# Starting a masked attention layer inside the last steps of the feed-forward layer before it: scores of its first batch and weight transposes interleaved with those steps

**Profile.** How to read it: one execution, slowest core, us unless ns; L and a number is a source line. 1 busy time by engine, 2 the same in 40 slices (tenths; PEclk the granted TensorE clock), 3 DMA queues, 4 the chain that set the end, 5 groups by cost and what they waited for, 6 DMA issues and landing times.

```text
span 570.1 us, 12397 instructions
## 1 busy us (share of the span) xinstructions
PE 479.2 (84%) x3906; PEld 397.3 (70%) x3906; DVE 351.3 (62%) x1258; ACT 310.1 (54%) x675; POOL 202.1 (35%) x431
## 2 busy tenths in 40 slices
PE   2448999999998899974889999999999898499980
PEld 1237677777766589963777877777777678499970
DVE  8885777778774156756577778678778433112203
ACT  2213676767767525563476666565666654246540
POOL 7240002231222223445110012543543657765550
PEclk9998999999999999996799999999999999889995
DMA  6404333243322990004454324334320120232107
GB/s 167 118 29 132 101 114 96 89 132 98 90 65 107 422 371 28 3 1 142 127 178 128 100 76 127 99 106 121 115 72 18 47 52 20 79 84 74 44 19 221
DMA packets 52267, 60.06 MB, mean 105 GB/s; under 512 B 7633, under 2 KB 43354, under 8 KB 50928
## 3 DMA queue, kind: packets, MB, share of 16 engines
q1 hardware_dynamic: 47248, 52.99, 29.7%
q0 software_dynamic: 2272, 4.24, 2.3%
q10 hardware_dynamic: 2688, 2.10, 1.2%
HBM read 30.01 MB, written 29.23 MB: 104 GB/s over the span
## 4 chain that ended last, share of the span: by engine, by line
PE 49%; DVE 5%; issue 4%; ACT 4%; DMA 4%; POOL 3%; SPq 1%; POOLq 0%; ACTq 0%; DVEq 0%
PE ps L1493 6%; PE ps L1546 6%; PE ps L1734 5%; PE ps L1724 5%; PE ps L1529 5%; PE ps L1549 5%; PE ps L1458 3%; PE ps L1460 2%; PE ps L1459 2%; ACT probs L906 2%; PE ps L1558 1%; DMA k_dram<-qk_parts 1%; DMA k_blocks<-y_dram 1%; PE ps L1785 1%; PE ps L1702 1%
## 5 line engine op out<-in xcount | busy, mean ns | idle before, releaser
L906 ACT ACTIVATE probs<-ps 128x512 f32<-128x512 f32 x256 | 147.6, 597 | 77.2 <-PE ps L1549 72.4
L1529 PE MATMUL ps<-k_blocks,q_stacks 128*128 128x256 f32 x512 | 119.8, 318 | 15.0 <-DVE row_max L1145 8.1
L1153 DVE CUSTOM_DVE_ANT_0 ps<-ps,mask_q 128x256 f32<-128x256 f32 x256 | 102.7, 452 | 38.4 <-PE ps L1529 37.5
L1549 PE MATMUL ps<-q_stacks,k_blocks 128*128 128x256 f32 x512 | 105.9, 291 | 1.7 <-DMA q_stacks<-maxT 1.6
L1145 DVE TENSOR_REDUCE row_max<-ps 128x2 f32<-128x512 f32 x128 | 84.2, 687 | 30.8 <-PE ps L1529 29.7
L1549 PEld LDWEIGHTS ps<-q_stacks,k_blocks 128*128 128x128 f32 x512 | 87.3, 190 | 21.6 <-issue 10.6
L1529 PEld LDWEIGHTS ps<-k_blocks,q_stacks 128*128 128x128 f32 x512 | 81.6, 198 | 21.5 <-DVE row_max L1145 10.8
L1493 PE MATMUL ps<-probs,v_aug 128*32 128x256 f32 x1024 | 68.5, 385 | 4.8 <-ACT probs L906 3.7
L765 POOL TENSOR_SCALAR max_split<-row_max 128x16 fp32r<-128x16 f32 x32 | 6.5, 204 | 180.7 <-DVE row_max L1145 81.3
L1546 PE MATMUL ps<-mask_k,neg_mask_eye 128*128 128x512 f32 x128 | 54.5, 426 | 0.2 <-DMA q_stacks<-maxT 0.2
L710 POOL DMA_INDIRECT y_dram<-x_ring x39 | 41.2, 1058 | 24.5 <-ACT x_ring L1004 18.5
(11 more groups left out here) (212 smaller groups left out, 821.0 us busy)
## 6 DMA issues: line engine op xcount, KB each, us to landing
slots_dram<-x_ring SPq DMA_DIRECT2D x1, 10400.0 KB, 28.8
q_stacks<-q_dram SPq DMA_DIRECT2D x32, 256.0 KB
q_dram<-qk_parts SPq DMA_DIRECT2D x16, 384.0 KB, 3.6
k_dram<-qk_parts SPq DMA_DIRECT2D x16, 384.0 KB, 3.9
k_blocks<-k_dram SPq DMA_DIRECT2D x128, 48.0 KB
x_ring<-slots_dram SPq DMA_DIRECT2D x39, 65.0 KB, 2.0
ctx_in<-ctx SPq DMA_DIRECT2D x16, 128.0 KB, 2.2
mask_in<-mask_Bx1xSxS_ik SPq DMA_DIRECT2D x8, 256.0 KB, 2.9
```

Of the source, the lines that this page charges most:

```text
L906: eng.activation(probs[:, n // HPS % 2, n % HPS, :, :].rearrange("p k q -> p (k q)"), ps[:, head_bank(BANKS_T, n)[0], :], ACT.Exp).then_in ...
L1153: last = eng.tensor_tensor_reduce(out=scored, in0=scored, in1=mask_q[1 - r][:, i, :], scale=1.0, scalar=-3.0e38, op0=ALU.add, op1=ALU.max, ...
L1529: mm = eng.matmul(ps[:, bank, i * S:(i + 1) * S], q_stack[r][:, st, i * P:(i + 1) * P], k_blocks[r][:, st, j, :], start=True, stop=True)
L1549: mm = eng.matmul(ps[:, bank, k * S:(k + 1) * S], k_blocks[r][:, st, j, k * P:(k + 1) * P], q_stack[r][:, st, :], start=(l == 0), stop=(l ...
```

**Starting point.**

- median of 3 runs: 570.29 us (570.28 to 571.74)
- the profiled execution, its own time: 571.93 us
- span of the profile: 570.1 us
- PE (TensorE matmul) busy: 479.2 us (84%)
- DVE (VectorE) busy: 351.3 us (62%)
- ACT (ScalarE) busy: 310.1 us (54%)
- POOL (GpSimd) busy: 202.1 us (35%)

**Task.**

```python
x = x + _L0_xattn_ref(_layernorm(x), ctx_1024, ctx_1024, ...)          # 16 heads of 8
x = x + _L0_ffn_ref(_layernorm(x), L0_ffn_w1, L0_ffn_conv_w, L0_ffn_conv_b, L0_ffn_w2)
x = x + _L1_xattn_ref(_layernorm(x), ctx_1024, ctx_1024, mask_Bx1xSxS2_ik1, ...)
x = x + _L1_ffn_ref(_layernorm(x), L1_ffn_router_w, L1_ffn_fc1_w, L1_ffn_fc2_w)

def _L0_ffn_ref(x, w1, conv_w, conv_b, w2):
    h = bit_linear(x, w1)                # x quantised to int8 by row, w to -1, 0, 1
    h = depthwise_conv1d(h, conv_w, conv_b)
    return bit_linear(silu(h), w2)

def _L1_xattn_ref(query, key, value, mask, Wq, bq, Wk, bk, Wv, bv, Wo, bo):
    q, k, v = split_heads(query @ Wq + bq), split_heads(key @ Wk + bk), split_heads(value @ Wv + bv)
    logits = einsum('bhqd,bhkd->bhqk', q, k) / sqrt(8) + mask * -1e9
    return (softmax(logits) @ v, heads joined) @ Wo + bo

def _L1_ffn_ref(flat, router_w, fc1_w, fc2_w):
    for e in range(8):
        out = out + w_te[:, e:e + 1] * (silu(flat @ fc1_w[e].T) @ fc2_w[e].T)
```

**Patch.** The generic body -1 of the second attention no longer exists on TensorE, VectorE and ScalarE: its work is written out piece by piece in the feed-forward's last steps. The queries and keys of batch 0 are made one step earlier, and those of batch 1 inside the last two steps. Scores of batch 0 stand between the pieces of the last two steps (on TensorE heads 0 to 2 come in the last but one, heads 3 to 5 in the last, the others behind it), and their masked maxima stand on VectorE between the residuals. The experts' transposes are cut from eight pairs of halves into sixteen halves over three PSUM banks, and begin behind the first head's scores. The batch's maxima are transposed behind head 11 as before. GpSimd's order is unchanged, and SyncE issues the mask's and context's loads of the first two batches earlier. The sums are the same.

```diff
@@ -115,7 +115,8 @@
 
         BANK_W = (0, 1)
         BANK_X = (2, 3, 4)
-        BANKS_E = ((2, 3), (5, 6))
+        BANKS_HEAD = (0, 2)
+        BANKS_E = (3, 4, 5)
         BANK_XT = 2
         BANK_Y = (3, 4)
...
         def misc_bank(l, b):
 
-            return 0 if l == 1 and isinstance(b, int) and b == -2 else BANK_M
+            if l == 1 and isinstance(b, int) and b < 0:
+                return BANKS_HEAD[b + 2]
+            return BANK_M
 
         def ffn_steps(eng, step, before):
 
 
-            for b in range(NB + 1):
+            for b in range(NB - 3):
                 if b in before:
                     before[b]()
                 step(b, b % 2)
...
-                    else:
-                        eng.wait_ge(att[0].cT_ps, NB)
+                if l == 1 and b == -2:
+                    eng.wait_ge(att[0].cT_ps, NB)
+                    context_load(eng, a, 0)
+                    mask_load(eng, a, 0)
+                    eng.wait_ge(a.k_q, 1)
+                    mask_load(eng, a, 1)
+                    eng.wait_ge(a.cT_ps, 1)
+                    context_load(eng, a, 1)
+                elif exists(b + 2) and after(b, -1 if l == 1 else -2):
+                    eng.wait_ge(a.cT_ps, b + 2)
                     context_load(eng, a, b + 2)
                     if l == 1:
-                        if after(b, -2):
-                            eng.wait_ge(a.k_q, b + 2)
+                        eng.wait_ge(a.k_q, b + 2)
                         mask_load(eng, a, b + 2)
...
-        def expert_copies(eng, e):
-            for w in range(2):
-                eng.wait_ge(fc_ps, 2 * e + w + 1)
-                at = e * EW + w * EC * P
-                eng.activation(experts[:, at:at + EC * P], ps[:, BANKS_E[e % 2][w], :], ACT.Copy).then_inc(fc_done, 1)
-            if e + 4 < E:
-                expert_load(eng, e + 4)
+        def expert_copy(eng, u):
+
+            eng.wait_ge(fc_ps, u + 1)
+            eng.activation(experts[:, u * EC * P:(u + 1) * EC * P], ps[:, BANKS_E[u % 3], :], ACT.Copy).then_inc(fc_done, 1)
+            if u % 2 == 1 and u // 2 + 4 < E:
+                expert_load(eng, u // 2 + 4)
...
-            ffn_steps(eng, step, {NB - 2: lambda: attention_scalar(eng, 1, "head"),
-                                  1: lambda: attention_scalar(eng, 0, "tail")})
+            a = att[1]
+            ffn_steps(eng, step, {1: lambda: attention_scalar(eng, 0, "tail")})
+
+            ffn_silu(eng, NB - 2, 0)
+            int_copy(NB - 4)
+            context_copy(eng, a, 0, BANKS_HEAD[0])
+            rounding(NB - 3)
+            eng.wait_ge(a.qk_ps, 1)
+            high_parts(eng, 1, BANKS_HEAD[0])
+            xT_copy(NB - 5)
+
+            ffn_silu(eng, NB - 1, 1)
+            int_copy(NB - 3)
+            rounding(NB - 2)
+            xT_copy(NB - 4)
+
+            int_copy(NB - 2)
+            rounding(NB - 1)
+            expert_copy(eng, 0)
+            context_copy(eng, a, 1, BANKS_HEAD[1])
+            xT_copy(NB - 3)
+
+            int_copy(NB - 1)
+            eng.wait_ge(a.qk_ps, 2)
+            eng.wait_ge(a.to_dram, 2 * DMA)
+            high_parts(eng, 1, BANKS_HEAD[1])
+            expert_copy(eng, 1)
+            expert_copy(eng, 2)
+            xT_copy(NB - 2)
+            expert_copy(eng, 3)
+
+            expert_copy(eng, 4)
+            value_copy(eng, 1, 0)
+            expert_copy(eng, 5)
+            mask_copy(eng, 0)
             xT_copy(NB - 1)
+            for u in range(6, 10):
+                expert_copy(eng, u)
+            max_copy(eng, 1, 0, 0)
+            for u in range(10, 2 * E):
+                expert_copy(eng, u)
...
+        def masked_max(eng, t, n):
+
+            a = att[1]
+            if n == 0:
+                hold(eng, a.k_q, t + 1)
+            hold(eng, a.s_ps, t * 16 + n + 1)
+            for i in range(NT):
+                scored = ps[:, head_bank(BANKS_S, n)[0], i * S:(i + 1) * S]
+                last = eng.tensor_tensor_reduce(
+                    out=scored, in0=scored, in1=mask_q[t % 2][:, i, :], scale=1.0, scalar=-3.0e38,
+                    op0=ALU.add, op1=ALU.max, accum_out=row_max[:, i, n:n + 1])
+            last.then_inc(a.s_max, 1)
...
-            ffn_steps(eng, step, {NB - 1: lambda: attention_vector(eng, 1, "head"),
-                                  1: lambda: attention_vector(eng, 0, "tail")})
+            ffn_steps(eng, step, {1: lambda: attention_vector(eng, 0, "tail")})
+
+            step(NB - 3, 1)
+            low_parts(eng, 1, 0, BANKS_HEAD[0])
+            step(NB - 2, 0)
+
+            keep_factors(NB - 2)
+            quant_scale(NB - 1)
+            quant_clip(NB - 1)
+            masked_max(eng, 0, 0)
+            residual(NB - 2)
+            masked_max(eng, 0, 1)
+            masked_max(eng, 0, 2)
+
+            keep_factors(NB - 1)
+            masked_max(eng, 0, 3)
+            residual(NB - 1)
+            low_parts(eng, 1, 1, BANKS_HEAD[1])
+            for n in range(4, H):
+                masked_max(eng, 0, n)
...
-        def expert_transposes(eng, e):
+        def expert_transposes(eng, u):
+
+            e, w = u // 2, u % 2
             eng.wait_ge(fc_loaded[e % 4], (e // 4 + 1) * 2 * DMA)
-            if e >= 2:
-                eng.wait_ge(fc_done, 2 * e - 2)
-            for w in range(2):
-                for c in range(EC):
-                    mm = eng.transpose(ps[:, BANKS_E[e % 2][w], c * P:(c + 1) * P],
-                                       fc_raw[e % 4][:, w, c * P:(c + 1) * P], ident[:, :])
-                mm.then_inc(fc_ps, 1)
+            if u == 0:
+                eng.wait_ge(h_act, NB)
+            elif u < 3:
+                eng.wait_ge(g_round, NB * NT)
+            else:
+                eng.wait_ge(fc_done, u - 2)
+            for c in range(EC):
+                mm = eng.transpose(ps[:, BANKS_E[u % 3], c * P:(c + 1) * P],
+                                   fc_raw[e % 4][:, w, c * P:(c + 1) * P], ident[:, :])
+            mm.then_inc(fc_ps, 1)
...
+        def scores(eng, l, b, r, n):
+
+            a = att[l]
+            st, j = n // HPS, n % HPS
+            if n % 8 == 0:
+                eng.wait_ge(a.stack[n // 8], (b + 1) * 5 * DMA)
+            bank, back = head_bank(BANKS_S, n)
+            if n >= back or after(b, 0):
+                eng.wait_ge(a.s_max, b * 16 + n - back + 1)
+            for i in range(NT):
+                mm = eng.matmul(ps[:, bank, i * S:(i + 1) * S], q_stack[r][:, st, i * P:(i + 1) * P],
+                                k_blocks[r][:, st, j, :], start=True, stop=True)
+            mm.then_inc(a.s_ps, 1)
...
-            ffn_steps(eng, step, {NB - 2: lambda: attention_tensor(eng, 1, "head"),
-                                  1: lambda: attention_tensor(eng, 0, "tail")})
+            a = att[1]
+            ffn_steps(eng, step, {1: lambda: attention_tensor(eng, 0, "tail")})
+
+            int_transposes(NB - 4)
+            ffn_hidden(eng, NB - 1, 1, 0)
+            eng.wait_ge(a.ctx_in, DMA)
+            eng.wait_ge(h_act, NB - 1)
+            context_transposes(eng, a, BANKS_HEAD[0])
+            ffn_hidden(eng, NB - 1, 1, 1)
+            eng.wait_ge(a.cT_sb, 1)
+            eng.wait_ge(ln_f0.xs, 1)
+            qk_products(eng, 1, 0, BANKS_HEAD[0])
+            output(NB - 4)
+            tokens(NB - 5)
+            act_transposes(NB - 2)
+
+            int_transposes(NB - 3)
+            output(NB - 3)
+            tokens(NB - 4)
+            act_transposes(NB - 1)
+
+            int_transposes(NB - 2)
+            scores(eng, 1, 0, 0, 0)
+            expert_transposes(eng, 0)
+            scores(eng, 1, 0, 0, 1)
+            output(NB - 2)
+            eng.wait_ge(a.ctx_in, 2 * DMA)
+            eng.wait_ge(h_act, NB)
+            context_transposes(eng, a, BANKS_HEAD[1])
+            tokens(NB - 3)
+            scores(eng, 1, 0, 0, 2)
+
+            int_transposes(NB - 1)
+            eng.wait_ge(a.cT_sb, 2)
+            eng.wait_ge(ln_f0.xs, 2)
+            qk_products(eng, 1, 1, BANKS_HEAD[1])
+            expert_transposes(eng, 1)
+            scores(eng, 1, 0, 0, 3)
+            output(NB - 1)
+            scores(eng, 1, 0, 0, 4)
+            expert_transposes(eng, 2)
+            tokens(NB - 2)
+            scores(eng, 1, 0, 0, 5)
+            expert_transposes(eng, 3)
+
+            scores(eng, 1, 0, 0, 6)
+            expert_transposes(eng, 4)
+            scores(eng, 1, 0, 0, 7)
+            eng.wait_ge(fx_new, NB)
+            value_products(eng, 1, 0)
+            expert_transposes(eng, 5)
+            scores(eng, 1, 0, 0, 8)
+            mask_transposes(eng, 0)
             tokens(NB - 1)
+            expert_transposes(eng, 6)
+            scores(eng, 1, 0, 0, 9)
+            expert_transposes(eng, 7)
+            expert_transposes(eng, 8)
+            scores(eng, 1, 0, 0, 10)
+            expert_transposes(eng, 9)
+            scores(eng, 1, 0, 0, 11)
+            eng.wait_ge(a.kT_sb, 1)
+            max_transposes(eng, 1, 0, 0)
```

(87 more changed lines are left out.)

71 lines of the change are left out of this document (24 added, 47 removed).

**Outcome.** New time over old: 0.984, so faster.

The changed kernel takes 562.11 us (median of 4 runs, 561.37 to 563.69) against 570.54 us for the kernel before (4 runs, 570.28 to 571.74): a ratio of 0.984, with a 95% interval of 0.980 to 0.987, or 8.4 us less. The profiled execution took 561.37 us with a span of 559.6 us (before 571.93 and 570.1).

A forecast was written before the change was run, and what follows sets the result against it. Body 0's start was taken as bound by batch 1's DRAM round trip and VectorE's masked maxima, with TensorE bounding what follows. Starting 9 us earlier gives 570.3 - 9.0 = 561.3 us, range 557.5 to 565.5.

The forecast's parts named there:

- From 258 to 270 us no engine is full, and the work moves into the idle time.: Between the feed-forward's last steps and body 0: TensorE busy 4.61 of 12 us, so moved work fills idle time.
- Batch 0's stack should be there near 260 us.: Feed-forward's last steps: batch 0's low parts done near 251 instead of 259.7 us, stack loaded near 260, releasing the scores.
- TensorE meets the first scores before the stack has landed, and the last residual slips by 3 us.: Feed-forward's last steps: the output product waits behind the scores, so the last residual slips 3 us, to about 270.
- The write is issued at 271 to 272 us, ends near 278, the maxima's load lands near 283.5.: Batch 1's queries and keys to DRAM: low parts at 271 to 272 instead of 281.9 us, maxima's load 10 us earlier.
- VectorE's maxima end near 284 us, and body 0 starts at 284 to 285.: Second bound before body 0: 1.05 us per head, twelve heads remaining after 271.5 us take 12.6 us; gain 9 us.
- What follows only moves.: Behind body 0's start: the rest is bound by TensorE and only moves, so the 9 us gain stays.
- The strongest way to the other side: TensorE's in-order queue stalls at the first scores; last residual slips over 13 us, ending at 573 us; slower: chance 0.04.

**Why the prediction was right.**

**The main cause.** The first body of the masked layer opens 11.2 us earlier (282.48 against 293.71 us), and the kernel gets 8.4 us shorter (562.11 against 570.54). Three paths open that body, and they had been nearly tied: the round trip of batch 1's queries and keys through DRAM, with the maxima's load queued behind it on SyncE; batch 0's sixteen masked maxima on VectorE; and the experts' transposes on TensorE, with the second loads of their buffers and the copies on ScalarE. The change moved all three by 10 to 12 us, from 41.0, 43.5 and 44.1 to 29.2, 33.0 and 34.2 us, counted from the feed-forward's last hidden product. Each is needed for the body to open that early. With the queries and keys alone put back it opened 5.5 us later and the kernel took 567.46 us (0.992 of the kernel before, where the changed kernel has 0.984); with the transposes alone put back 8.5 us later and 570.68 us, no measurable gain over the kernel before. With the scores and maxima alone put back it opened 4.3 us later and the kernel took 565.01 us; its ratio of 0.987 (0.982 to 0.993) overlaps the changed kernel's (0.980 to 0.987), so for this part the later start is seen in one trace and the loss of time isn't settled.

**"From 258 to 270 us no engine is full, and the work moves into the idle time."** Right. TensorE was busy 4.61 us of these 12 and is now busy 8.52; VectorE went from 7.58 to 9.70.

**"Batch 0's stack should be there near 260 us."** Right: the low parts were done at 251.8 us, and the first scores ran at 260.44, released by the stack's load. The loads, which had been put at some 4 us by an estimate with no row behind it, took 3.9 (256.50 to 260.40).

**"TensorE meets the first scores before the stack has landed, and the last residual slips by 3 us."** The wait came, 2.60 us, but the slip was 0.9 us (268.46 against 267.56). The steps ahead had become shorter, as batch 0's queries and keys no longer stand between two of them (TensorE waited 1.93 us for the next output product's input, where it had waited 3.34), and the residual behind the delayed output product waited 0.33 us for it. This term was mis-sized by 2.1 us, on the cautious side.

**"The write is issued at 271 to 272 us, ends near 278, the maxima's load lands near 283.5."** The write was issued at 270.27 and its successors on SyncE at 277.20. The path was right and 1.5 us faster than said; that follows from the slip. What landed last was batch 1's first keys, at 281.93 us, and not the maxima.

**"VectorE's maxima end near 284 us, and body 0 starts at 284 to 285."** The time was nearly right, its reason wrong. Four heads did fit in ahead of the low parts, and the other twelve ran from 270.16 to 282.18 us, 12.0 us where 12.6 were said. But a head doesn't cost VectorE 1.05 us:

```profile
278.57 0.43 DVE L1212 CUSTOM_DVE_ANT_0 ps<-ps,mask_q 128x256 f32<-128x256 f32 x1 [0.23 <-PE ps L1597]
278.92 0.14 DVE L1212 DVE_READ_ACCUMULATOR2_ANT row_max<- 128x1 f32 x1
278.92 0.47 DVE L1212 CUSTOM_DVE_ANT_0 ps<-ps,mask_q 128x256 f32<-128x256 f32 x1
279.30 0.14 DVE L1212 DVE_READ_ACCUMULATOR2_ANT row_max<- 128x1 f32 x1
```

The second instruction starts 0.35 us after the first, so the means of the two (0.45 us) can't be added up. The page of the kernel before has 102.7 us busy for 128 heads, 0.80 each, and with the scores and maxima alone put back the last twelve heads took 9.9 us without a gap. In the changed kernel VectorE also waited six times for a score product, 1.9 us in all, since TensorE has the experts' transposes between the scores. So this bound was TensorE's order as much as VectorE's work, the term was 2.7 us too large, and that 12.0 lies near 12.6 is luck. Body 0's first shifted product started at 282.48, behind a score product that had waited for batch 1's first keys. The gain there is 11.2 us where 9 were forecast.

**"What follows only moves."** Nearly: the last scatter of routed rows is 11.1 us earlier, the span of the profiled execution 10.5 us shorter. Over all runs it is 8.4 us (interval about 7.4 to 11.3). So the forecast of 561.3 us, 0.8 from the median, owes its closeness to two errors that nearly cancel, 2 us too little at the body's start and 2 us too much at the end; how much of the second is the spread of single runs isn't settled.

**What the sum left out.** The experts' path had no term. It was treated as filler, yet in the changed kernel its last copy was done only 0.3 us before the body opened (34.2 of 34.4 us), within 0.3 us of the keys' load (33.9 us), and putting it back alone left no gain that can be measured. The reason is in a DMA: the buffers are loaded a second time only once the first transposes have been copied, and with those copies late, the last load was issued 3.9 us later, beside more of the other loads, took 8.02 us instead of 4.2, and TensorE idled 3.56 us for it. For a change that moves the queries, keys and scores but not the transposes, the same sum would have given the same 561 us, and that kernel took 570.68.

**The clock** had no term either. TensorE's granted clock was 0.50 (1.2 GHz) from 262 to 278 us, after 4.12 us of work in the 8 us ahead; the changed kernel has 1.00 (2.4 GHz) from 270 us on. In the kernel before, with its gaps filled by useless transposes and nothing moved, the scores before batch 1's keys sped up, eight transposes took 0.87 instead of 1.71 us, and body 0 opened 3.3 us earlier. The time fell to 0.997 (0.994 to 0.9998) of before. Of the 3.3 us, 0.7 come from a shorter write (5.75 against 6.42 us). So the clock can have a share, up to some 3 of the 11 us at the body's start, but it isn't the main cause; in the changed kernel itself its share wasn't measured. By the Trainium skill, "TensorE: Matmul & The Clock Gate", Part 1, TensorE's array is throttled by default, at 1.2 GHz, and its own activity releases it to 2.4 GHz; the trace agrees, with 0.50 from 262 to 278 us, where TensorE had gaps, and 1.00 in the same stretch once useless work filled them.

**The strongest way to the other side**, that TensorE in program order stands so long at the first scores that the steps slip by more than 13 us, did not come: its waits were 2.60 us for the stack and 1.85 us for VectorE.

**What to carry to other kernels.**

When work is moved ahead into idle time, list every wait of the first instruction behind it and give each a path of its own with a time; the new start is that of the path that ends last after the move, and a path that looks like filler (here weight transposes that free buffers for the next loads) can take all of it back. Undo the parts one at a time, and compare traces from a mark ahead of the change, as executions may differ by microseconds in what precedes it. An idle TensorE cost twice here, once in the gap and once in the half clock of the work behind it (eight transposes took 1.71 us behind the gaps and 0.87 with the gaps filled). And add up a bound from the busy time of a group, or from the starts in the timeline, not from the mean lengths of instructions that overlap.

**What the runs showed of the hardware.**

- Batch 0's and batch 1's key writes have the same size, 384 KB. Batch 0's took 3.94 us in the changed kernel. Batch 1's took 3.94 and 3.96 us in the two runs with the experts' transposes put back (alone, and together with the scores), where no weight load lay beside it; 4.39 with the queries and keys put back, where only the last expert's load was issued near it; 6.42 in the kernel before and 5.75 in it with its gaps filled, beside more of these loads; and 6.25 in the changed kernel. So a write of this size took up to 2.5 us more beside weight loads. With the second loads left out of the changed kernel it still took 5.7 us; there, as in the changed kernel itself, a 16 KB packet of a queue called "instruction" lay beside it for 0.96 us. Whether that packet is the cause stays open. In the first attention layer three more such writes took 5.9 us with such a packet and no weight load beside them, and the three traces that have them reach the feed-forward's last hidden product 249.9 to 250.5 us into the span, where the other five reach it at 247.5 to 248.1. So much of what executions differ by ahead of the change may come from these writes.
- The last 256 KB weight load took 4.2 us from issue to landing in the changed kernel (its second loads took 2.8 to 4.8 us in all) and 8.02 us when issued 3.9 us later with the transposes alone put back, where the DMA engines were 0.89 busy over 10 us.
- Two masked maximum instructions of VectorE, 0.43 and 0.47 us long by the timeline, start 0.35 us apart; twelve heads of two each took 9.9 us.
- 40 useless 128x128 transposes in the gaps of one engine raised the granted clock from 270 to 282 us from 0.65 to 1.00, and the kernel before took 0.997 of its time (0.994 to 0.9998), so the gain is hardly clear of the noise.
